# Early weights of a Mamba-2 layer: four column blocks instead of row blocks and halves, with the adapter rows second

### What does this kernel compute?

```python
# x: 8 sequences x 128 tokens x 512
base = einsum('btd,od->bto', x, W)                       # dense weight, 512 x 512
logits = einsum('btd,ed->bte', x, Wr) + language bias    # 8 experts
gates = top-2 softmax(logits)
h = einsum('btd,erd->bter', x, A)                        # adapter rows, 8 x 16
hidden = base + 2 * einsum('bter,bte,eor->bto', h, gates, B)

proj = hidden @ in_proj_w.T                              # 18,560 x 512: gate, conv input, dt
hBC = silu(conv(hBC, conv_w) + conv_b)                   # 4 taps, per channel
...                                                      # scan, gating, norm, output product
x = x + mamba2(hidden);  x = x + ffn(cond2(x))
```

### Which lines change?

The dense weight is loaded in four column blocks (each holds all four k of 128 outputs, in pieces of 512 bytes where there were 2 KB), and multiplied output tile by output tile. Quads 0 to 2 are loaded and multiplied in four column blocks too. The adapter rows are the second load and the adapter product runs before the second row of keep-awake products, of which there are 18 and 10 instead of 14 and 14. The convolution weight and bias go to SyncE's queue, behind the first block of quad 0; two parameter arrays are issued by ScalarE later.

```diff
-WARM_START, WARM_LOAD = 14, 14
+WARM_START, WARM_LOAD = 18, 10
-HALVED = (1, 2)
+D_PARTS = 4
+IN_PARTS = (0, 1, 2)
...
+            def load_conv():
+                sy.dma_start(cw[:], conv_w).then_inc(conv_loaded, 16)
+                sy.dma_start(cb[:], conv_b).then_inc(conv_loaded, 16)
             def load_w(i):
                 need(sy, proj_done, i - W_SLOTS + 1)
-                if i in HALVED:
-                    sy.dma_start(wq[i][:, 0:KT // 2, :], in_w[i][:, 0:KT // 2, :]).then_inc(w_begun[i], 16)
-                    sy.dma_start(wq[i][:, KT // 2:, :], in_w[i][:, KT // 2:, :]).then_inc(w_loaded[i], 16)
+                if i in IN_PARTS:
+                    for n in range(D_PARTS):
+                        cols = slice(n * QW // D_PARTS, (n + 1) * QW // D_PARTS)
+                        sy.dma_start(wq[i][:, :, cols], in_w[i][:, :, cols]
+                                     ).then_inc(w_begun[i][n] if n < D_PARTS - 1 else w_loaded[i], 16)
+                        if i == 0 and n == 0:
+                            load_conv()
                     return
...
             sy.dma_start(xT[:], x_t).then_inc(x_loaded, 16)
-            for k in range(KT):
-                sy.dma_start(cwt[:, k, :], cond_wt[:, k, :]).then_inc(cwt_loaded[k], 16)
-                if k == 1:
-                    sy.dma_start(cat_[:], cond_at).then_inc(cat_loaded, 16)
+            sy.dma_start(cat_[:], cond_at).then_inc(cat_loaded, 16)
+            for n in range(D_PARTS):
+                cols = slice(n * DM // D_PARTS, (n + 1) * DM // D_PARTS)
+                sy.dma_start(cwt[:, :, cols], cond_wt[:, :, cols]).then_inc(cwt_loaded[n], 16)
...
-            act.dma_start(cw[:], conv_w).then_inc(conv_loaded, 16)
-            act.dma_start(cb[:], conv_b).then_inc(conv_loaded, 16)
-            act.dma_start(dcol[:], d_col).then_inc(par_loaded, 16)
-            act.dma_start(ncol[:], norm_col).then_inc(par_loaded, 16)
             act.wait_ge(route, 4)
...
             A(lg[:], ex[:], ACT.Ln, bias=ones[:, 0:1]).then_inc(dt_act, 1)
+            act.dma_start(dcol[:], d_col).then_inc(par_loaded, 16)
+            act.dma_start(ncol[:], norm_col).then_inc(par_loaded, 16)
             act.wait_ge(conv_loaded, CONV_LOADS)
...
-            keep_awake(WARM_LOAD)
-            def dense(k, banks):
-                pe.wait_ge(cwt_loaded[k], 16)
-                for o in banks:
-                    M(psC[o][:, 0:SEQ], cwt[:, k, o * P:(o + 1) * P], xT[:, k, :], start=k == 0, stop=False)
-            dense(0, range(KT))
-            dense(1, range(KT))
             pe.wait_ge(cat_loaded, 16)
             for k in range(KT):
                 last = M(psS[1][:, 0:P], xT[:, k, :], cat_[:, k, :], start=k == 0, stop=k == KT - 1)
             last.then_inc(low_done, 1)
+            keep_awake(WARM_LOAD)
+            def dense(n):
+                pe.wait_ge(cwt_loaded[n], 16)
+                for o in range(n * KT // D_PARTS, (n + 1) * KT // D_PARTS):
+                    for k in range(KT):
+                        M(psC[o][:, 0:SEQ], cwt[:, k, o * P:(o + 1) * P], xT[:, k, :], start=k == 0, stop=False)
+            for n in range(D_PARTS):
+                if n == D_PARTS - 1:
+                    ...                          # the turns of gated and hrow, as before
+                dense(n)
...
             def project(i, ps):
-                if i in HALVED:
-                    return project_halves(i, ps)
-                pe.wait_ge(w_loaded[i % W_SLOTS], 16 * (i // W_SLOTS + 1))
+                if i not in IN_PARTS:
+                    pe.wait_ge(w_loaded[i % W_SLOTS], 16 * (i // W_SLOTS + 1))
                 for t in range(QT):
+                    if i in IN_PARTS and t * D_PARTS % QT == 0:
+                        n = t * D_PARTS // QT
+                        pe.wait_ge(w_begun[i][n] if n < D_PARTS - 1 else w_loaded[i], 16)
                     for k in range(KT):
                         last = M(ps[:, t * P:(t + 1) * P], wq[i % W_SLOTS][:, k, t * P:(t + 1) * P], hT[:, k, :],
                                  start=k == 0, stop=k == KT - 1)
```

More of the change, by code:

```diff
@@ L235, in build @@
         hpar_kept, label_ready, label_done = sem("hpar_kept"), sem("label_ready"), sem("label_done")
-        cwt_loaded, cbt_loaded = [sem(f"cwt_loaded{i}") for i in range(KT)], sem("cbt_loaded")
+        cwt_loaded, cbt_loaded = [sem(f"cwt_loaded{i}") for i in range(D_PARTS)], sem("cbt_loaded")
         head_loaded, conv_loaded, par_loaded = sem("head_loaded"), sem("conv_loaded"), sem("par_loaded")
         wdt_loaded, w_loaded = sem("wdt_loaded"), [sem(f"w_loaded{i}") for i in range(W_SLOTS)]
-        w_begun = {i: sem(f"w_begun{i}") for i in HALVED}
+        w_begun = {i: [sem(f"w_begun{i}_{n}") for n in range(D_PARTS - 1)] for i in IN_PARTS}
         wo_loaded = [sem(f"wo_loaded{i}") for i in range(WO_SLOTS)]
@@ L1033, in _ @@
             last.then_inc(low_done, 1)
[L1034 to L1043, removed]
+            keep_awake(WARM_LOAD)
[6 more added lines that the diff above has]
+                if n == D_PARTS - 1:
+                    pe.wait_ge(consts, 7)
+                    pe.wait_ge(gated_done, 1)
+                    turn(psT[:, 0:SEQ], gated[:].rearrange("p e r -> p (e r)"), ident[:]).then_inc(gated_turned, 1)
+                    pe.wait_ge(head_loaded, HEAD_LOADS)
+                    turn(psO[:, 3 * P:3 * P + 2], hrow[:], ident[0:2, 0:2])
+                    pe.wait_ge(label_ready, 1)
+                    M(psO[:, 3 * P + 2:3 * P + 2 + NL], keep_src[0:1, :], lab_row[:], start=True, stop=True).then_inc(label_done, 1)
+                dense(n)
             pe.wait_ge(hg_done, 1)
```

### What did one profiled run look like?

One profiled execution on the slowest core, in us unless ns is written; L12 is line 12 of the kernel. 1 busy time (PEld: TensorE's weight loads), 2 busy tenths in 40 slices (PEclk: granted clock), 3 DMA queues, 4 the chain that ended last, 5 costly groups with the idle time before them and its releaser, 6 DMA issues.

```text
span 265.3 us, 5140 instructions; the slowest of 8 cores (262.8 to 265.3 us)
## 1 busy us (share of the span) xinstructions
PE 256.8 (97%) x1881; PEld 208.1 (78%) x1881; DVE 213.5 (80%) x536; ACT 148.9 (56%) x304; POOL 86.4 (33%) x137
## 2 busy tenths in 40 slices
PE   8699999999999999999999999999999999999995
PEld 6599999998878787969696969696978787646443
DVE  5125879979899789969995999599969997992684
ACT  0227556787373729585647663864567448773340
POOL 3006020004435061508451523344243521292240
PEclk9889999999999999999999999999999999999999
DMA  5999999999999999999999999999999986912001
GB/s 100 264 314 276 303 335 333 327 343 333 329 332 327 335 229 352 332 331 346 293 336 327 330 268 348 322 314 345 315 346 292 339 261 219 258 30 64 8 1 40
DMA packets 22794, 72.27 MB, mean 272 GB/s; under 512 B 11237, under 2 KB 11665, under 8 KB 16241
## 3 DMA queue, kind: packets, MB, share of 16 engines
q1 hardware_dynamic: 21897, 71.46, 86.9%
q10 hardware_dynamic: 728, 0.29, 0.4%
q0 software_dynamic: 144, 0.20, 0.3%
HBM read 69.33 MB, written 0.37 MB: 263 GB/s over the span
## 4 chain that ended last, share of the span: by engine, by line
PE 88%; DVE 4%; DMA 4%; ACT 1%; POOL 1%; issue 1%; SPq 0%; DVEq 0%; POOLq 0%
PE psG L1067 24%; PE psH L1067 22%; PE psO L1147 19%; PE psY L1119 6%; DMA cat<-cond_at 4%; PE psT L1110 3%; PE psH L1147 3%; PE psS L1096 3%; PE psH L1057 1%; DVE cv L771 1%; POOL gs L517 1%; PE psY L1233 1%; PE psS L1032 1%; PE psS L1233 1%; PE psH L1292 1%
## 5 line engine op out<-in xcount | busy, mean ns | idle before, releaser
L1067 PE MATMUL psG<-hT,wq 128*128 128x128 f32 x576 | 67.3, 275 | 0.1
L1067 PEld LDWEIGHTS psG<-hT,wq 128*128 128x128 f32 x576 | 65.9, 192 | 0.6 <-DVE cv L771 0.3
L1067 PEld LDWEIGHTS psH<-hT,wq 128*128 128x128 f32 x512 | 59.5, 192 | 2.0
L1067 PE MATMUL psH<-hT,wq 128*128 128x128 f32 x512 | 59.8, 275 | 0.0
L771 DVE SCALAR_TENSOR_TENSOR cv<-psH,cw,cv 128x127 f32<-128x127 f32 (+2 forms) x216 | 56.7, 336 | 0.9 <-ACT cv L530 0.9
L1147 PE MATMUL psO<-wo,xn 128*128 128x512 f32 x112 | 51.7, 604 | 0.0
L530 ACT ACTIVATE cv<-psH,cb,cw 128x128 f32<-128x128 f32 x72 | 27.0, 456 | 33.9 <-PE psH L1067 31.8
L401 POOL TENSOR_TENSOR sq<-sq 128x256 f32<-128x256 f32 x15 | 11.1, 741 | 106.0 <-ACT sq L566 106.0
L1147 PEld LDWEIGHTS psO<-wo,xn 128*128 128x128 f32 x112 | 20.1, 189 | 22.3 <-issue 22.3
L786 DVE TENSOR_TENSOR_SCAN LM<-psS,keep_gt 128x512 f32<-128x512 f32 x32 | 37.2, 1203 | 0.0
L560 ACT ACTIVATE xn<-xg,ncol 128x128 f32<-128x128 f32 x64 | 20.4, 388 | 15.5 <-DVE xg L811 15.5
(11 more groups left out here) (236 smaller groups left out, 297.3 us busy)
## 6 DMA issues: line engine op xcount, KB each, us to landing
wq<-in_w SPq DMA_DIRECT2D x34, 1024.0 KB, 20.4
wo<-out_w SPq DMA_DIRECT2D x16, 1024.0 KB, 21.4
raw<-w_gate_up SPq DMA_DIRECT2D x11, 512.0 KB, 20.5
raw<-w_down SPq DMA_DIRECT2D x4, 704.0 KB, 18.7
wq<-in_w SPq DMA_DIRECT2D x4, 512.0 KB, 13.9
gu_s<-ws_dram SPq DMA_DIRECT2D x1, 1408.0 KB, 7.5
cwt<-cond_wt SPq DMA_DIRECT2D x4, 256.0 KB, 9.2
c2wt<-cond_wt SPq DMA_DIRECT2D x1, 1024.0 KB, 6.4
```

Of the source, the lines that this page charges most:

```text
L1067: last = M(ps[:, t * P:(t + 1) * P], wq[i % W_SLOTS][:, k, t * P:(t + 1) * P], hT[:, k, :], start=k == 0, stop=k == KT - 1)
```

### How fast was the old version?

| what | us |
|---|---|
| time, median of 3 runs (lowest, highest) | 268.02 (267.09, 268.77) |
| the profiled execution's own time | 267.07 |
| its span on the slowest core | 265.3 |
| spans of the eight cores | 262.8 to 265.3 |
| PE busy | 256.8 (97%) |
| DVE busy | 213.5 (80%) |
| ACT busy | 148.9 (56%) |
| chain that ended last: PE | 88% |
| chain that ended last: DMA | 4% (`cat<-cond_at`) |

### What was expected?

The prediction took the transfers, through weight 3's landing before the fourth projection, as the limit; 0.2 us for fewer bytes ahead and perhaps 0.5 us for fewer issues and a better filled start gave 0.7 us off: 267.3 us, range 265.0 to 271.3.

### Faster or slower?

Slower: a run takes 1.5% more time than it did.

The changed kernel takes 271.82 us (median of 6 runs, the lowest 270.56) against 267.83 us (6 runs) before: ratio 1.0149, 95% interval 1.0123 to 1.0175. It is slower by 1.5%, about 4 us.

A forecast was written before the change was run, and what follows sets the result against it.

The forecast's parts named there:

- the front of the kernel would get 2 to 3 us shorter: Kernel start: adapter products run before the dense weight is complete, and the first projection starts 2 to 3 us sooner.
- this gain would not reach the end: Fourth projection, starting at 30.10 us: it waits for projection weight 3, behind the same megabytes, so the end moves less.
- weight 3 would land 0.7 us sooner: Load of the fourth projection's weight: it lands 0.7 us sooner, and the kernel's time falls by as much.
- 64 KB moved behind it: Loads ahead of weight 3: 64 KB of small parameter rows leave, saving 0.2 us at 276 GB/s.
- a better filled start: Start of the load stream: with four fewer issues on ScalarE's queue, it saves perhaps 0.5 us.
- the sum: Whole kernel: the change in time equals the shift of weight 3's landing, 0.7 us off.
- the term that was put at nothing: Loads ahead of weight 3: 4 MB in pieces of 512 bytes, named as counting against the gain, given no time.
- The way to the other side: Loads ahead of weight 3: small pieces run at 241 GB/s, weight 3 lands 3.4 us later, 271.4 us; slower 0.23.

### Why was the prediction wrong?

The forecast was 267.3 us, with a range of 265.0 to 271.3; the kernel takes 271.82 us, 1.5% slower. The main cause: quads 0 to 2, the first three 1 MB projection weights, now come in twelve transfers of 256 KB with pieces of 512 bytes, and those run at 236 GB/s from 12 to 21 us where the old ones ran at 293; so weight 3, the fourth, which stands behind them, lands 2.6 us later in the mean of the cores (30.99 us against 28.36), and the product that needs it starts 2.36 us later in the mean and 3.53 us later on the core that ends last. With only these three quads loaded and multiplied as before, the kernel took 266.92 and 267.95 us, as the kernel before does beside it (266.34 to 267.57).

- **That the front of the kernel would get 2 to 3 us shorter** held. The first projection starts at 14.96 us in the mean of the cores, where it was 17.16.
- **That this gain would not reach the end, because weight 3's landing binds** held, and was the useful step, though the profile gave the wait before that product to VectorE. In the kernel before, the weight landed at 29.93 us on the slowest core and its product began at 30.10; on five of the eight cores it had landed 0.3 to 1.2 us before TensorE came to it, so it bound only just. After the change the same wait is 3.50 us long on core 3 and bears the weight's name. With the quads put back and all the rest of the change kept, TensorE started quad 0 early and then waited 1.22, 0.23 and 1.12 us for weights on core 5, and its span was 264.1 us, where it had been 263.4.
- **That weight 3 would land 0.7 us sooner** is the step that failed. I took off 0.2 us for 64 KB moved behind it and 0.5 for a better filled start, and named the 512-byte pieces as a doubt, without a price in the sum. It landed 2.6 us later in the mean. Between 3 and 12 us the stream was in fact faster (231 GB/s in the mean of the cores against 219), but between 12 and 30 us it was slower by 58 GB/s in the mean, which is about 1 MB, a whole weight. What had been moved when weight 3 landed was nearly the same, 7.16 MB against 7.25. So the term that was put at nothing, 4 MB in pieces of 512 bytes, was the largest. The Trainium skill, "DMA: Bandwidth & Descriptors", Specifications, gives 512 bytes as the least size at line rate; the runs disagree: in transfers of 1 MB, 512-byte pieces ran at 261 GB/s and 2 KB pieces at 315 in the same stretch.
- **The way to the other side** had the pieces run at 241 GB/s and weight 3 land 3.4 us later, 271.4 us. The rate is close to what happened (236 GB/s). That the time is close too is in part luck: the weight landed 2.6 us later in the mean, and the half clock below adds to it. It had a chance of only 0.23, its 271.4 us stood just outside the stated range, and it was half of the mechanism. With pieces of 2 KB but still four transfers a quad the kernel took 270.49 and 271.68 us; with pieces of 2 KB and one transfer a quad it came to 1.0026 (0.9995 to 1.0057) of the kernel before; with one transfer but 512-byte pieces it took 268.9 to 270.9 us (ratio 1.0113, 0.9992 to 1.0233) and weight 3 landed 1.6 us later than before. Either alone makes the weight late. With 2 KB pieces in four transfers the slower stream explains little of that: by 30 us a core had moved 7.66 MB, before 7.78, and weight 3 still landed 2.1 us later; why stays open. The same page of the Trainium skill, Rules for kernel authors, asks for 1 MiB or more per transfer for most bandwidth; the trace agrees with it: the same 2 KB pieces ran at 257 GB/s in transfers of 256 KB and at 315 in transfers of 1 MB, from 12 to 21 us.
- **The half clock was missing from the sum.** After 2.79 us of waiting on core 5, the slowest, TensorE's granted clock fell to 0.50 and the product that needs weight 3 took 6.75 us for 3.81; on two other cores 5.44 us. 3.53 us of later start and 2.94 us of slow product are the 6.5 us by which core 5's span grew (263.4 to 269.9). The prediction had TensorE arrive early and wait, but priced that wait at nothing beyond its length. With ten small products put into the wait, the product took 3.81 us on each of the six cores at full clock that were traced, and the slowest core's span came to 2.8 us over that of the kernel before (267.7 us against 264.9, six executions), where the changed kernel is 4.0 us slower. With 2 KB pieces the same ten products took the slowest core's span from 269.7 to 268.5 us, and that kernel still took 270.3 us, 1.0133 of the kernel before. So the late weight carries most of the loss, and the half clock about 1.2 us of it, an estimate from these few executions. The Trainium skill, "TensorE: Matmul & The Clock Gate", HAM oscillation, describes this pattern of a DMA wait with a cold product behind it; the trace of core 5 agrees, with a granted clock of 1.00 before the wait and 0.50 behind it, while core 3 waited 3.50 us and kept 1.00.

### What carries over to other kernels?

Where an early stage was fed by a full DMA queue, a finer cut let the first product start sooner and made the weight behind it in the queue later; find the first weight for which TensorE waits, and ask only whether that one lands sooner. Keep both pieces and transfers large ahead of the critical weight: re-laying the blocks in memory, for 2 KB pieces in the same small transfers, did not help here. A wait of a few microseconds in front of a product can have a second price, the clock of that product, and since the kernel's time is that of the slowest of eight cores, the core that pays both sets it.

### What did the runs show of the hardware?

- The same 3 MB with the same 2 KB pieces ran at 257 GB/s in twelve transfers and at 315 GB/s in three, with all cores loading at once (12 to 21 us). With pieces of 512 bytes it was 236 and 261 GB/s. Two traces of the same loads gave 236 and 246.
- Four transfers of 32 partitions each, with pieces of 8 KB, ran at 224 GB/s at a DMA share of 1.03 to 1.05; TensorE, waiting for the whole quad, started quad 0 at 18.0 to 20.6 us, where with one transfer a quad of 512-byte or 2 KB pieces it started at 14.9 to 16.7.
- On core 5 SyncE's queue issued weight 3's transfer at 21.87 us instead of 9.41 when the transfers in front had small pieces; the DMA share there was 0.90 from 12 to 21 us, against 1.01 before. An early issue did not make an early landing: with the transfers of 32 partitions it was issued at 13.7 to 14.6 us and landed the latest of all, at 31.78 us in the mean. Whether the late issue costs anything in the changed kernel was not shown.
- In the kernel with four transfers a quad and 2 KB pieces, 7.78 MB had been moved when weight 3 was complete, against 7.25 before, though it stands behind the same loads: being next in the queue did not keep the bytes of later loads behind it.
- The clock fell after a wait of 2.79 us on core 5 and not after 3.50 us on core 3 of the same execution (product 3.81 us): the length of a wait doesn't tell alone whether its product runs at half clock.
